# A causal linear-attention stack on eight cores: both 64-token squares of a head in one matmul, the state product on the turned result, one mask operation over four banks

## Chip, cores, metric

The kernel runs on the 8 cores of one Trainium2 chip. Each core has half of one of four sequences: the even cores the first 512 tokens, the odd ones the last 512 (with the first 512 as a prefix, of which only keys and values are formed in the last layer). The metric is the device time of the slowest core in microseconds (us); lower is better.

## What is computed

Six layers of causal linear attention with a feed-forward block on tokens of 128 features, and after them three residual blocks with quantised weights. The part around the change, cut from the reference (16 heads, 8 features a head, `m` = 16 random features):

```
Qp, Kp = phi(q), phi(k)
kv = einsum('bhclm,bhcld->bhcmd', Kc, Vc)
kv_pre = cumsum(kv, axis=2) - kv
scores = where(tril, einsum('bhcim,bhcjm->bhcij', Qc, Kc), 0)
num = einsum('bhcij,bhcjd->bhcid', scores, Vc) + einsum('bhcim,bhcmd->bhcid', Qc, kv_pre)
den = scores.sum(-1) + einsum('bhcim,bhcm->bhci', Qc, ks_pre)
out = num / (den[..., None] + 1e-6)
a = out @ Wo + bo ; h1 = ln(x + a) ; x = ln(h1 + relu(h1 @ W1 + bf1) @ W2 + bf2)
```

The chunk length can be chosen freely: what a query owes to tokens ahead of its chunk comes from the running sum of keys times values (the state) instead of from scores.

## The kernel before

A **task** is 256 tokens of one layer (two chunks of 128, `CPT = 2`); a layer is four tasks, six layers 24, of which 22 are full and two (`P0`, `P1`, the prefix in the last layer) only form keys, values and state. The names below are those of the bank table `STEADY`, which says for each step of TensorE which of the eight PSUM banks it fills and how many iterations it lags behind:

- `QP`, `KP`, `VP`: the projections; `LQK` (`logits`): the features' logits of queries and keys, into banks 0 to 3. ScalarE turns them into `phi_q`, `phi_q_by_parity` (zeros where the row belongs to the other head of a pair) and `phi_k`.
- `SC0`, `SC1` (`scores`, L477 to 504): scores of heads 0 to 7 and 8 to 15, into banks 0 to 3. A chunk is cut into squares of 64 tokens, and the three squares on or below the diagonal are formed.
- VectorE multiplies them by the causal mask (`mask`, L1373 to 1384), a pair of banks and half of the heads at a time: four operations of 1024 elements a partition in a task.
- `AVM`: `attend_chunks` (L506) multiplies masked scores by values, 32 output rows and 128 columns a matmul; `attend_state` (L526) adds the state product in the same banks. ScalarE copies the sum to SBUF (`attn_copy`), `attention_by_token` (L609) turns it (`T`, one bank), VectorE divides numerators by denominators (`divide`), and the result is turned again (`AT`) and projected (`WO`).
- `KT`, `KV`: keys by token, and keys times values (`key_values`, L545), which VectorE adds to the state (`add_state`).
- `HT`, `W1a`, `W1b`, `W2`: the feed-forward block, two tasks behind; `XD`: the next layer's input.

Each engine has its own queue, written out by hand. In iteration `it`, `layers(it)` of TensorE (L699) lays out the attention of task `it - 1`, the feed-forward block of `it - 2`, the scores of `it`, and the projections of `it + 1`; `ITERATIONS` runs from -1 to 18, and `end()` writes out what is left. A step claims its banks (`claim`, `released`): it waits until the last holder's reader has finished. A float32 matmul of the program is two records in the profile; one of float32r is one.

## Time and profile before

| | us |
|---|---|
| median of 3 runs (lowest to highest) | 339.47 (338.87 to 339.53) |
| span of the profiled execution, slowest of 8 cores | 337.4 (all cores 333.4 to 337.4) |
| TensorE matmul busy | 319.4 (95%) |
| VectorE busy | 244.4 (72%) |
| ScalarE busy | 215.7 (64%) |
| GpSimd busy | 155.0 (46%) |

The profiled execution has no time of its own beside its span; the median of the runs is 2.1 us above the span, for what lies around the first and last instruction. Busy is the time in which at least one instruction of the engine ran; several small matmuls can run at once, so what a block of them costs is read from its start to the next block's start. The chain of work that ended last lies on TensorE for 84% of the span and on VectorE for 5%.

### The profile page before, as it was taken

What the parts mean: (1) busy time and instruction counts of PE and PEld (TensorE: products, weight loads), DVE (VectorE), ACT (ScalarE), POOL (GpSimd) and SP (SyncE); (2) the same over time, 40 slices, a digit from 0 to 9 for tenths busy, and PEclk for the clock granted to TensorE, in tenths of its full rate; (3) what the DMA queues carried; (4) which work ended last, traced back from release to release, by engine and by line L of the source; (5) the groups of instructions that cost most, each with busy time, mean ns of one, the idle gap of its engine ahead of it and who ended that gap; (6) DMA issues with size and microseconds to landing.
All of it is one profiled execution on the core that took longest, in us unless ns stands there. A gap on an engine that the chain in (4) does not pass through costs nothing.

```text
span 337.4 us, 15259 instructions; the slowest of 8 cores (333.4 to 337.4 us)
## 1 busy us (share of the span) xinstructions
PE 319.4 (95%) x6409; PEld 269.1 (80%) x6409; DVE 244.4 (72%) x565; ACT 215.7 (64%) x463; POOL 155.0 (46%) x233
## 2 busy tenths in 40 slices
PE   8978999999999999999999999999999997899993
...
DMA packets 4631, 11.00 MB, mean 33 GB/s; under 512 B 652, under 2 KB 2004, under 8 KB 4564
## 3 DMA queue, kind: packets, MB, share of 16 engines
...
q14 instruction: 15, 0.12, 0.1%
...
## 4 chain that ended last, share of the span: by engine, by line
PE 84%; DVE 5%; issue 5%; ACT 4%; POOL 2%; POOLq 0%; DVEq 0%; ACTq 0%
PE banks L520 11%; PE banks L669 11%; PE banks L491 11%; PE banks L591 7%; PE banks L606 7%; PE banks L599 6%; PE banks L649 6%; PE banks L540 4%; PE banks L624 3%; PE banks L568 3%; PE banks L615 3%; PE banks L656 3%; PE banks L556 2%; PE banks L475 2%; PE banks L573 2%
## 5 line engine op out<-in xcount | busy, mean ns | idle before, releaser
L1382 DVE TENSOR_TENSOR scores_masked<-banks,causal 128x1024 f32<-128x1024 f32 x88 | 103.8, 1219 | 24.2 <-PE banks L491 22.4
L1782 POOL TENSOR_TENSOR ln_rstd<-ln_var_eps,minus_half 128x2 f32<-128x2 f32 x22 | 15.5, 705 | 74.7 <-DVE ln_var_eps L1402 74.3
L520 PE MATMUL banks<-scores_masked,v_padded 128*32 128x128 f32 x1408 | 45.3, 274 | 1.6 <-issue 1.2
L669 PE MATMUL banks<-w_ffn,ff_feat 128*128 128x128 f32 x352 | 43.8, 276 | 0.4 <-ACT ff_feat L1138 0.4
L491 PE MATMUL banks<-phi_q_by_parity,phi_k 32*64 32x256 f32 (+1 forms) x1408 | 42.3, 334 | 1.4 <-DVE scores_masked L1382 0.5
L1056 ACT ACTIVATE lines_squares<-banks,b_qk 128x256 f32<-128x256 f32 x92 | 36.1, 474 | 10.4 <-PE banks L573 10.4
L669 PEld LDWEIGHTS banks<-w_ffn,ff_feat 128*128 128x128 f32 x352 | 41.3, 192 | 1.2 <-issue 0.6
L520 PEld LDWEIGHTS banks<-scores_masked,v_padded 128*32 128x32 f32 x1408 | 38.2, 110 | 3.1 <-issue 3.1
L1138 ACT ACTIVATE ff_feat<-banks,tables_by_feature 128x256 f32<-128x256 f32 x88 | 36.7, 479 | 5.5 <-PE banks L656 4.0
L491 PEld LDWEIGHTS banks<-phi_q_by_parity,phi_k 32*64 32x64 f32 x1408 | 27.7, 131 | 12.6 <-issue 4.4
L1073 ACT ACTIVATE phi_q<-banks 128x512 f32<-128x512 f32 x22 | 13.2, 598 | 35.9 <-PE banks L591 35.9
L1066 ACT ACTIVATE phi_q_by_parity<-banks,other_head_bias 128x512 f32<-128x512 f32 x44 | 30.3, 691 | 1.7 <-PE banks L591 1.7
L1786 POOL TENSOR_TENSOR ln_rstd<-ln_var_eps,minus_half 128x2 f32<-128x2 f32 x22 | 15.3, 695 | 33.9 <-DVE ln_var_eps L1410 33.8
L1805 POOL TENSOR_TENSOR x_feat_lo<-x_feat,x_feat_hi 128x256 fp32r<-128x256 f32 x24 | 17.7, 737 | 19.9 <-ACT x_feat L1110 10.1
L649 PE MATMUL banks<-h_feat_hi,w_hi 128*128 128x256 f32 x88 | 26.1, 320 | 0.0
L1455 DVE SCALAR_TENSOR_TENSOR state<-banks,head_parity,state 128x32 f32<-128x32 f32 x84 | 17.2, 246 | 8.4 <-PE banks L556 6.2
L1810 POOL TENSOR_TENSOR h_feat_lo<-h_feat,h_feat_hi 128x256 fp32r<-128x256 f32 x22 | 16.2, 738 | 14.4 <-ACT h_feat L1122 14.4
L649 PE MATMUL banks<-h_feat_hi,w_lo 128*128 128x256 f32 x88 | 22.6, 280 | 0.0
L1430 DVE TENSOR_SCALAR x_normed_cur<-ln_in,ln_stats,ln_rstd 128x128 f32<-128x128 f32 x40 | 12.0, 343 | 13.7 <-POOL ln_rstd L1786 12.9
L1106 ACT ACTIVATE attn_feat<-banks 128x256 f32<-128x256 f32 x22 | 8.5, 385 | 18.9 <-PE banks L606 18.8
L1099 ACT ACTIVATE attn_num_den<-banks,den_eps 128x512 f32<-128x512 f32 x22 | 15.1, 686 | 7.9 <-PE banks L540 6.8
L591 PE MATMUL banks<-lines_squares,w_lines 32*64 32x256 f32 x368 | 17.1, 399 | 3.1 <-DVE scores_masked L1382 1.6
...
## 6 DMA issues: line engine op xcount, KB each, us to landing
...
```

The costliest lines, as they stand in the source:

```text
L491: return nc.tensor.matmul(P[where, g, CH * at:CH * at + CH * (halves.stop - halves.start)], k, q.rearrange("p h a i -> p (h a i)"), start= ...
L520: ins = nc.tensor.matmul(attn_bank(f)[to:to + 32, CH * s:CH * s + CH], VP[:, buf, s, 8 * f + 2 * g + par, :], SM[:, f, g, 1 - s, :, par, : ...
L591: ins = nc.tensor.matmul(logit_banks(t, keys)[to:to + 64, f, :], w.rearrange("p h c -> p (h c)"), QS[rg, t % 2, keys, what, :], start=(wha ...
L599: ins = nc.tensor.matmul(chunks(step, t)[:, s, :], feats[:, CH * s:CH * s + CH], w, start=True, stop=True)
L606: ins = nc.tensor.transpose(chunks(step, t)[:, s, :], tok[:, s, :], IDN[:, :])
L649: nc.tensor.matmul(half(step, t, i), w[:, l % 2, 128 * f:128 * f + 128], HFH[:, buf, :], start=(i == 0 and n == 0), stop=False, skip_group ...
L669: ins = nc.tensor.matmul(chunks("W2", t)[:, s, :], Y[:, t % 2, f, CH * s:CH * s + CH], WD[:, l, f, :], start=(first and s == 0 and f == ti ...
L1056: ins = nc.scalar.activation(QS[:, t % 2, n, what, :], half(step, t), function, bias=BQK[:, LAYERS * n + l:LAYERS * n + l + 1], scale=S_X)
L1066: return nc.scalar.activation(QE[:, t % 2, :, par, :].rearrange("p (f q) i -> p f q i", f=2), logit_banks(t, False).rearrange("p f (q i) - ...
L1138: ins = nc.scalar.activation(Y[:, t % 2, f, :], half(step, t, i), ACT.Relu, bias=column("bf1", t // NBLK * FT + f))
L1382: nc.vector.tensor_tensor(SM[:, f, 2 * pair:2 * pair + 2].rearrange("p g s h a i -> p g s (h a i)"), by_chunk_, MASK[:, :, :, :, :].rearra ...
L1805: nc.gpsimd.tensor_tensor(XL[:, t % 2, :], XT[:, t % NBLK, :], XH[:, t % 2, :].bitcast(F32), ALU.subtract).then_inc(xl_ready, 1)
```

## The change

- Scores are formed for the diagonal 64-token squares alone: 32 matmuls of 128 columns in a task instead of 16 of 256 and 16 of 128, in one run that claims banks 0 to 3 at once (`SC` for `SC0`, `SC1`).
- The mask is one operation of 2048 elements a partition over the four banks instead of four of 1024.
- `attend_squares`: the tokens of both squares of a chunk lie on the 128 partitions, and the values of the two squares in different columns of `VP`, so one matmul (128 rows, 32 stationary columns, 64 moving columns) does both squares of a head. It is 32 matmuls as before, of 64 columns instead of 128, into one bank.
- The square below the diagonal is now owed to the state. The state is kept at each 64 tokens: `key_values` streams 64 columns instead of 32, and VectorE runs `own_sums`, `sums_of_chunks` and two `add_state` operations instead of four.
- The state product comes after the turn: `attention_by_token` writes into banks 0 to 3, and `attend_state` adds to it with `phi_q` (64 tokens) stationary and 32 state columns moving: 32 matmuls instead of 16 of 128 columns. `divide` reads banks 0 to 3, in two multiplications instead of one.
- `VP` is filled by two operations of 64 partitions instead of one. `AVM` and `T` no longer share their step with the state product.
- The orders of all engines are written anew; of TensorE's 27 warm-up matmuls 18 are left. `lora_b_by_rank`, `lora_weights` and two tables (now in the memory of old weights) go ahead of the last two tasks' feed-forward block.

The diff, cut to what the prediction speaks of (indentation shortened, `END`, the queues and the host's order of tokens left out):

```diff
-STEADY = [("AVM", 1, (4, 5)), ("HT", 2, (6,)), ("KT", 0, (7,)), ("SC0", 0, (0, 1, 2, 3)), ("XD", 3, (6,)),
-          ("W1b", 2, (5,)), ("T", 1, (4,)), ("W1a", 2, (7,)), ("VP", -1, (6,)), ("SC1", 0, (0, 1, 2, 3)), ("AT", 1, (4,)),
-          ("QP", -1, (5,)), ("KP", -1, (7,)), ("W2", 2, (6,)), ("WO", 1, (4,)), ("LQK", -1, (0, 1, 2, 3)), ("KV", 0, (7,))]
+STEADY = [("AVM", 1, (4,)), ("HT", 2, (6,)), ("KT", 0, (5,)), ("T", 1, (0, 1, 2, 3)), ("XD", 3, (6,)),
+          ("W1a", 2, (4,)), ("W1b", 2, (7,)), ("AT", 1, (5,)), ("SC", 0, (0, 1, 2, 3)), ("QP", -1, (4,)),
+          ("WO", 1, (6,)), ("KP", -1, (7,)), ("W2", 2, (5,)), ("VP", -1, (4,)), ("LQK", -1, (0, 1, 2, 3)),
+          ("KV", 0, (7,))]
...
-if held is not None and held[0] in ("SC0", "SC1"):
-    eng.wait_ge(scores_masked, 4 * nth(held[1]) - (3 if held[0] == "SC0" else 1) + bank // 2)
-elif held is not None and held[0] == "AVM":
-    eng.wait_ge(o_copied, nth(held[1]))
+if held is not None and held[0] == "SC":
+    eng.wait_ge(scores_masked, nth(held[1]))
+elif held is not None and held[0] == "T":
+    eng.wait_ge(divided, nth(held[1]))
...
     def scores(t, f):
...
+        for s in range(CPT):
+            for g in range(4):
+                rg = slice(32 * g, 32 * g + 32)
+                for h in range(2):
+                    at, to = CH * s + HALF * h, CH * (2 * f + s)
+                    ins = nc.tensor.matmul(P[HALF * h:HALF * h + HALF, g, to:to + CH],
+                                           PK[rg, buf, f, at:at + HALF],
+                                           QE[rg, buf, 4 * f + 2 * s + h].rearrange("p a i -> p (a i)"),
+                                           start=True, stop=True, skip_group_check=True)
+                if f == 1 and s == CPT - 1 and g == 3:
+                    ins.then_inc(scores_full, 1)
...
-    def attend_chunks(t, halves=range(2)):
...
+    def attend_squares(t, part):
+        buf = t % 2
+        if part == 0:
+            if t == 0:
+                pe.wait_ge(col_ready, 1)
+            emptied(pe, "VP", t)
+            claim(pe, "AVM", t)
+            pe.wait_ge(scores_masked, nth(t))
+        for g in (2 * part, 2 * part + 1):
+            for s in range(CPT):
+                for n in range(4):
+                    to, (f, par) = CH * g + HALF * s, divmod(n, 2)
+                    ins = nc.tensor.matmul(whole("AVM", t)[32 * n:32 * n + 32, to:to + HALF],
+                                           VP[:, buf, s, 8 * f + 2 * g + par, :], SM[:, buf, g, f, s, par, :],
+                                           start=True, stop=True, skip_group_check=True)
+        if part == 1:
+            fill("AVM", t, ins)
...
+    def attend_state(t, h):
+        buf = t % 2
+        pe.wait_ge(state_1 if h else state_0, t + 1)
+        at_s = ((1 - buf, 1, NEXT), (buf, 0, NEXT)) if h == 0 else ((buf, 0, LATE), (buf, 1, LATE))
+        for f in range(2):
+            for g in range(4):
+                rg = slice(32 * g, 32 * g + 32)
+                for s, (b, chunk, k) in enumerate(at_s):
+                    if h == 0 and s == 0 and t % NBLK == 0:
+                        continue
+                    at = CH * s + HALF * h
+                    slots = slice(SLOT * h, SLOT * h + SLOT)
+                    ins = nc.tensor.matmul(attended_tokens()[HALF * s:HALF * s + HALF, g, 2 * f:2 * f + 2, slots],
+                                           PQ[rg, buf, f, at:at + HALF], SF[rg, b, chunk, f, :, k, :],
+                                           start=False, stop=True, skip_group_check=True)
+        if h == 1:
+            ins.then_inc(attn_full, 1)
...
-    def key_values(t):
+    def key_values(t, s):
...
+        for f in range(2):
+            for g in range(4):
+                heads = VP[:, t % 2, s, 8 * f + 2 * g:8 * f + 2 * g + 2, :].rearrange("p n x -> p (n x)")
+                ins = nc.tensor.matmul(key_sums(t)[32 * g:32 * g + 32, s, f, :],
+                                       KTK[:, t % 2, s, f, 32 * g:32 * g + 32], heads,
+                                       start=(s == 0 and f == 0), stop=True, skip_group_check=True)
...
     def attention_by_token(t):
         claim(pe, "T", t)
+        emptied(pe, "AVM", t)
+        for g in range(4):
+            ins = nc.tensor.transpose(P[:, g, 0:CH], OS[:, g, :], IDN[:, :])
+        ins.then_inc(o_turned, 1)
...
-    def mask(t, f, pair):
+    def mask(t):
...
+        dve.wait_ge(scores_full, nth(t))
+        nc.vector.tensor_tensor(SM[:, t % 2].rearrange("p g f s a i -> p g (f s a) i"),
+                                P[:, 0:4, :].rearrange("p g (n i) -> p g n i", i=HALF),
+                                MASK[:, :].unsqueeze(1).unsqueeze(1).to_broadcast([128, 4, 4 * CPT, HALF]),
+                                ALU.mult).then_inc(scores_masked, 1)
...
     def divide(t):
+        dve.wait_ge(attn_full, nth(t))
...
+        for h in range(2):
+            ins = nc.vector.tensor_tensor(AK[:, h, :].rearrange("p (g n d) -> p g n d", g=4, d=DH),
+                                          attended_tokens()[:, :, :, SLOT * h:SLOT * h + DH],
+                                          den[:, :, :, h].unsqueeze(3).to_broadcast([128, 4, 4, DH]), ALU.mult)
+        ins.then_inc(divided, 1)
...
+    def own_sums(t):
+        full(dve, "KV", t)
+        if t == 0:
+            dve.wait_ge(par_ready, 1)
+        else:
+            dve.wait_ge(state_1, t)
+        nc.vector.tensor_tensor(KVS[:, :, :, :, :, :].rearrange("p s f a h c -> p (s f) a (h c)"),
+                                key_sums(t).rearrange("p s f (a x) -> p (s f) a x", a=2),
+                                PARM[:, :].unsqueeze(1).unsqueeze(3).to_broadcast([128, 2 * CPT, 2, 32]),
+                                ALU.mult).then_inc(drained[banks_of("KV", t)[0]], 1)
+    def sums_of_chunks(t):
+        emptied(dve, "KV", t)
+        both = KVS[:, :, :, :, :, :].rearrange("p s f a h c -> p (s f a) h c")
+        nc.vector.tensor_tensor(both[:, :, NEXT, :], both[:, :, NEXT, :], both[:, :, LATE, :], ALU.add) \
+            .then_inc(sums_ready, 1)
+    def add_state(t, s):
+        buf = t % 2
+        own = KVS[:, s].rearrange("p f a h c -> p (f a) h c")
+        to = SF[:, buf, s].rearrange("p f a h c -> p (f a) h c")
+        if s == 0:
+            dve.wait_ge(sums_ready, t + 1)
+            attended(dve, t - 2)
+            start = SF[:, 1 - buf, 1]
+        else:
+            dve.wait_ge(state_0, t + 1)
+            attended(dve, t - 1)
+            start = SF[:, buf, 0]
+        if s == 0 and t % NBLK == 0:
+            ins = nc.vector.tensor_copy(to, own)
+        else:
+            ins = nc.vector.tensor_tensor(to, own, start.rearrange("p f a h c -> p (f a) h c")[:, :, NEXT, :]
+                                          .unsqueeze(2).to_broadcast([128, 4, 2, SLOT]), ALU.add)
+        ins.then_inc(state_1 if s else state_0, 1)
```

TensorE's queue over one steady iteration, from the second product to the scores. `L520` is `attend_chunks`, `L540` `attend_state`, `L556` `key_values`, `L491` `scores`. Before:

```order
L669 MATMUL banks<-w_ffn,ff_feat 128x128 x8
L599 MATMUL banks<-w_attn,attn_feat 128x128 x2
L591 MATMUL banks<-lines_squares,w_lines 64x256 x8
L591 MATMUL banks<-lines_squares,w_squares 64x256 x8
L556 MATMUL banks<-v_padded,phi_k_tok 32x32 x16
L520 MATMUL banks<-scores_masked,v_padded 32x128 x32
L606 MATMUL banks<-identity,h_normed 128x128 x2
L624 MATMUL banks<-identity,phi_k 128x128 x4
L540 MATMUL banks<-phi_q,state 32x128 x16
L491 MATMUL banks<-phi_q_by_parity,phi_k 64x256 x8
L491 MATMUL banks<-phi_q_by_parity,phi_k 64x128 x8
```

and now (`L528` is `attend_squares`, `L626` the turn, `L550` `attend_state`, `L567` `key_values`):

```order
L680 MATMUL banks<-w_ffn,ff_feat 128x128 x4
L612 MATMUL banks<-w_attn,x_feat 128x128 x2
L603 MATMUL banks<-lines_squares,w_lines 64x256 x8
L603 MATMUL banks<-lines_squares,w_squares 64x256 x8
L567 MATMUL banks<-v_padded,phi_k_tok 32x64 x16
L680 MATMUL banks<-w_ffn,ff_feat 128x128 x4
L528 MATMUL banks<-scores_masked,v_padded 32x64 x32
L619 MATMUL banks<-identity,h_normed 128x128 x2
L635 MATMUL banks<-identity,phi_k 128x128 x4
L626 MATMUL banks<-identity,attn_num_den 128x128 x4
L550 MATMUL banks<-state,phi_q 64x2x16 x32
```

Half of the second product moved between `KV` and `AVM`; the turn stands ahead of the state product; the scores (`L506 ... 64x128 x32`) follow as one block after both first products and the turn of the divided result.

TensorE's queue around the first task's scores, before:

```order
L475 MATMUL banks<-identity 128x128 x3
L491 MATMUL banks<-phi_q_by_parity,phi_k 64x256 x8
L491 MATMUL banks<-phi_q_by_parity,phi_k 64x128 x8
L599 MATMUL banks<-w_attn,x_feat 128x128 x2
L475 MATMUL banks<-identity 128x128 x3
L491 MATMUL banks<-phi_q_by_parity,phi_k 64x256 x8
L491 MATMUL banks<-phi_q_by_parity,phi_k 64x128 x8
```

and now:

```order
L619 MATMUL banks<-identity,x_normed 128x128 x2
L506 MATMUL banks<-phi_q_by_parity,phi_k 64x128 x32
L580 MATMUL banks<-x_feat_hi,w_qk_hi 128x256
L580 MATMUL banks<-x_feat_hi,w_qk_lo 128x256
L585 MATMUL banks<-x_feat_lo,w_qk_hi 128x256
```

One block of scores stands where two stood, and the projections follow it at once.

VectorE's queue over one steady iteration, before:

```order
L1455 SCALAR_TENSOR_TENSOR state<-banks,head_parity,state 128x2x16 x4
L1418 TENSOR_SCALAR h_normed<-ln_in,ln_stats,ln_rstd 128x128 x2
L1316 BN_STATS ln_stats<-ln_in 128x6
L1410 TENSOR_SCALAR ln_var_eps<-ln_stats 128x2
L1430 TENSOR_SCALAR x_normed_cur<-ln_in,ln_stats,ln_rstd 128x128 x2
L1382 TENSOR_TENSOR scores_masked<-banks,causal 128x1024 x2
L1389 RECIPROCAL den<-banks 128x32
L1393 TENSOR_TENSOR attn_tok<-banks,den 128x256
L1469 TENSOR_TENSOR v_padded<-banks,layer_rows 128x16x2x8
L1382 TENSOR_TENSOR scores_masked<-banks,causal 128x1024 x2
```

and now:

```order
L1430 TENSOR_SCALAR ln_var_eps<-ln_stats 128x2
L1470 TENSOR_TENSOR key_sums_own<-key_sums_own 128x8x16
L1489 TENSOR_TENSOR state<-key_sums_own,state 128x128 x2
L1450 TENSOR_SCALAR x_normed_cur<-ln_in,ln_stats,ln_rstd 128x128 x2
L1407 RECIPROCAL den<-banks 128x32
L1412 TENSOR_TENSOR attn_tok<-banks,den 128x128 x2
L1398 TENSOR_TENSOR scores_masked<-banks,causal 128x2048
L1504 TENSOR_TENSOR v_padded<-banks,layer_rows 64x32x8 x2
```

The division now stands ahead of the mask of the next task, and both stand behind the normalisation `L1450`, which waits for GpSimd.

## Rows read from the trace of the kernel before

**Rows 1.** First part of the page, busy time, share and instructions of each engine

```profile
PE 319.4 (95%) x6409; PEld 269.1 (80%) x6409; DVE 244.4 (72%) x565; ACT 215.7 (64%) x463; POOL 155.0 (46%) x233
```

**Rows 2.** Span and mean granted TensorE clock, by core

```profile
core 6: 337.4 us, clock 0.997
```

**Rows 3.** Busy time by stretches of the same execution (us, engines, clock, DMA)

```profile
95.00:144.00 49.00, 48.91 (x1104) 41.73 (x1103) 38.21 (x85) 36.07 (x78) 25.63 (x36) 1.00 0.09 30
...
272.00:290.00 18.00, 15.67 (x373) 12.93 (x372) 12.52 (x29) 12.33 (x26) 7.04 (x10) 1.00 0.01 3
290.00:303.00 13.00, 11.24 (x242) 8.05 (x233) 8.39 (x18) 4.46 (x10) 2.88 (x4) 1.00 0.01 3
```

**Rows 4.** TensorE in order of time, one period (start us, length us, group)

```profile
130.48 1.95 PE L669 MATMUL banks<-w_ffn,ff_feat 128*128 128x128 f32 x16
132.26 0.61 PE L599 MATMUL banks<-w_attn,attn_feat 128*128 128x128 f32 x4
132.80 0.69 PE L591 MATMUL banks<-lines_squares,w_lines 32*64 32x256 f32 x16
133.28 0.64 PE L591 MATMUL banks<-lines_squares,w_squares 32*64 32x256 f32 x16
133.85 0.46 PE L556 MATMUL banks<-v_padded,phi_k_tok 128*32 128x32 f32 x32
134.13 1.97 PE L520 MATMUL banks<-scores_masked,v_padded 128*32 128x128 f32 x64
136.03 0.44 PE L606 MATMUL banks<-identity,h_normed 128*128 128x128 f32 x2
...
136.84 0.67 PE L540 MATMUL banks<-phi_q,state 32*32 32x128 f32 x32
137.43 0.91 PE L491 MATMUL banks<-phi_q_by_parity,phi_k 32*64 32x256 f32 x32
138.27 0.44 PE L606 MATMUL banks<-identity,x_normed_cur 128*128 128x128 f32 x2
...
142.76 1.95 PE L669 MATMUL banks<-w_ffn,ff_feat 128*128 128x128 f32 x16
```

**Rows 5.** TensorE in order of time, a gap in the attention product

```profile
160.52 1.07 PE L520 MATMUL banks<-scores_masked,v_padded 128*32 128x128 f32 x30 [0.54 <-issue]
```

**Rows 6.** Groups of VectorE by line (count, busy us, mean ns, idle before)

```profile
L1382 DVE TENSOR_TENSOR scores_masked<-banks,causal 128x1024 f32<-128x1024 f32 x88 | 103.8, 1219 | 24.2 <-PE banks L491 22.4
...
L1393 DVE TENSOR_TENSOR attn_tok<-banks,den 128x256 f32<-128x256 f32 x22 | 9.3, 424 | 0.8
...
L1389 DVE RECIPROCAL den<-banks 128x32 f32<-128x32 f32 x22 | 7.7, 349 | 4.5 <-PE banks L615 4.5
```

**Rows 7.** ScalarE: the sum's copy by line, and phi of one task in time

```profile
L1099 ACT ACTIVATE attn_num_den<-banks,den_eps 128x512 f32<-128x512 f32 x22 | 15.1, 686 | 7.9 <-PE banks L540 6.8
...
35.02 0.60 ACT L1073 ACTIVATE phi_q<-banks 128x512 f32<-128x512 f32 x1 [0.80 <-PE banks L591]
...
36.56 0.70 ACT L1066 ACTIVATE phi_q_by_parity<-banks,other_head_bias 128x512 f32<-128x512 f32 x1
```

**Rows 8.** TensorE in order of time, start of the program and last LQK of the loop

```profile
15.37 1.01 PE L491 MATMUL banks<-phi_q_by_parity,phi_k 32*64 32x256 f32 x32 [0.36 <-ACT phi_q L1073]
...
22.54 0.69 PE L591 MATMUL banks<-lines_squares,w_lines 32*64 32x256 f32 x16 [1.20 <-DVE scores_masked L1382]
...
33.80 0.69 PE L591 MATMUL banks<-lines_squares,w_lines 32*64 32x256 f32 x16 [1.12 <-ACT lines_squares L1056]
...
244.61 1.23 PE L591 MATMUL banks<-lines_squares,w_lines 32*64 32x256 f32 x12
```

**Rows 9.** TensorE in order of time, the last attention task (O1)

```profile
285.47 0.69 PE L591 MATMUL banks<-lines_squares,w_lines 32*64 32x256 f32 x16 [0.35 <-DVE scores_masked L1382]
...
297.12 1.08 PE L520 MATMUL banks<-scores_masked,v_padded 128*32 128x128 f32 x32 [0.39 <-DVE scores_masked L1382]
...
302.25 0.71 PE L599 MATMUL banks<-w_attn,attn_feat 128*128 128x128 f32 x4
```

730 lines of the change are left out of this document (329 added, 401 removed).

## The prediction

> **What bounds the kernel now.** I read the page first: TensorE is busy for 95% of the span [rows 1], at the full clock [rows 2], VectorE for 72%. A share says nothing of stages, so the windows come next: in a steady stretch of 49 us TensorE is busy 48.91 us, while in 272 to 303 us, where the last tasks have no neighbour to hide behind, it stands idle 4.1 of 31 us [rows 3]. So the loop is bound by what TensorE is given, and the start and the end partly by waits. Then the order of time on TensorE, where blocks follow without a gap and each block's price is read from its start to the next start [rows 4]. One period is 142.76 - 130.48 = 12.28 us. The blocks that the change touches: `KV` 134.13 - 133.85 = 0.28, `AVM` 136.03 - 134.13 = 1.90, state 137.43 - 136.84 = 0.59, scores 138.27 - 137.43 = 0.84 and a second block like it, 1.68. Together 4.45 us of 12.28. Gaps that no engine causes ("issue") lie in some of the attention products, as ahead of 160.52 [rows 5]. They would be there afterwards too; the change has more records (343 program matmuls, two each), and I keep the gaps as they are.
>
> **The change on TensorE, one period.**
> - `AVM`: 64 records now as before, of 64 columns instead of 128. Before, 1.90 us / 64 = 29.7 ns a record; `KV`, with the same 32 stationary columns and 32 moving ones, 0.28 / 32 = 8.8 ns [rows 4]. On the line between them 64 columns take 15.7 ns, so 1.00 us: -0.90. Bounds: 0.56 (8.8 ns) and 1.90 (no gain).
> - `KV`: 32 records of 64 columns, 15.7 ns, 0.50 us: +0.22. Bounds 0.28 and 0.95.
> - Scores: the block's 0.84 us holds 16 records of 256 columns and 16 of 128. `LQK` shows 16 of 256 with the same stationary shape in 133.28 - 132.80 = 0.48 us, 30 ns each [rows 4]. At half of that, 15 ns, the other 16 take 0.24, and 0.12 is left for changing the shape of the tiles at the block's end. Now 64 records of 128 columns and one such end: 0.96 + 0.12 = 1.08, so -0.60. Upper bound 64 x 22.5 ns (the remaining 0.36 us / 16) = 1.44.
> - State: 32 records of 128 columns become 64 of 32, in eight tiles at once. The nearest row is `KV`'s 8.8 ns, which has 32 columns too: 0.56 + 0.12 = 0.68, +0.09. Bounds: it could gain (64 records at half of 8.8, 0.40), or keep the old 0.59 / 32 = 18.4 ns, 1.18.
> - Half of the second product now stands between `KV` and `AVM`, which had one tile shape: two more changes of shape, +0.24. The turn `T`, the projections and the feed-forward block keep their count.
>
> Sum: -0.90 + 0.22 - 0.60 + 0.09 + 0.24 = **-0.95 us** of TensorE's work, 11.33 us a period.
>
> On the state product a rule speaks against the change. The trace's narrowest matmuls run at 8.8 ns because four tiles overlap [rows 4]. The Trainium skill (TensorEngine Tiling (Array Packing), Instruction Overhead) says that each matmul has about 60 cycles of overhead, so that a free size of 1 costs what 60 does, and advises against taking a tiling factor from a dimension that is already small. By that page, 60 cycles at 2.4 GHz being 25 ns and taken one after the other, the state block would be an estimated 1.6 us, and the period would gain nothing. The `KV` row is a third of it at 32 columns, so I keep the row; what the rule would do here is the third rival.
>
> **What else moves.** The mask: 1219 ns for 1024 elements and 424 ns for an operation of 256 [rows 6] give 1.035 ns an element, so 2048 take 2.28 us; four of 1219 were 4.88. VectorE gets 2.60 us back a task, and less than 1 us of it goes to the second multiplication of `divide`, the second half of `VP` and the sums. VectorE had 38.21 / 4 = 9.55 us of work in a period [rows 3] and falls to about 8. That is worth nothing by itself, since VectorE was not the bound; what counts is that one operation of 2.28 us now stands between all scores and `LQK`, which shares banks 0 to 3. TensorE has `QP`, `WO`, `KP`, half of `W2` and `VP` to do meanwhile: a projection product each for 0.4, 0.54 [rows 4] twice, 0.9, so 2.8 us against 2.28 + 0.2 of hand-over. It is covered by 0.3.
>
> The new ring is `LQK` - phi - copy - `T` - state - `divide` - scores - mask - `LQK`, all through banks 0 to 3. Its terms: 1.05 (`LQK`, 132.80 to 133.85), 2.24 for phi (35.02 to 37.26) and 0.69 for the copy [rows 7], at most 0.54 for `T`, 0.68, for the division 0.35 + 2 x 0.3, scores 1.08, mask 2.28, and six hand-overs at an estimated 0.15: 10.4 us. With 11.33 us of work TensorE stays the bound, by 0.9 us. But three edges are thin: the copy ends some 0.15 us after `HT` and `KT`, which cover it; the two `add_state` end at about the time when `T` does, behind the feed-forward sum's statistics; and `XD` waits for a normalisation that waits for GpSimd. I charge **0.25 us** a period for them. If this cover goes, the price is the lateness of the latest of the three, in full. Net -0.70.
>
> **The whole.**
> - Start: the mask's first half now ends at 15.37 + 1.08 + 0.15 + 2.28 = 18.9 instead of the four operations with a block of scores between; `LQK` stood at 22.54 behind 1.20 us of waiting for the mask [rows 8]. -3.6, and +0.5 since four warm-up matmuls come ahead of the first projections: -3.1. The nine warm-up matmuls that go filled waits and are worth nothing more.
> - From the first to the second of these `LQK` 11.26 us [rows 8], without a feed-forward block; the ring with its edges gives 10.6: -0.7.
> - 17 periods from 33.80 to 244.61, 12.40 each [rows 8]: 17 x -0.70 = -11.9.
> - End: `L2` and `L3` -0.95 each, since TensorE is full there: -1.9. From `LQK` of `O1` at 285.47 to its `WO` at 302.25 [rows 9] lie 16.8 us with waits for two masks; ring terms as above, twice through the turn, give some 15.3: -1.5. `O0` gives -0.5. The quantised weights' products, moved ahead, -0.5, as the chain behind them lies on VectorE and GpSimd. Together -4.4.
>
> Sum -20.1: span 337.4 [rows 2] - 20.1 = 317.3. The median of the runs stands 2.1 us above the span of the profiled execution, so **319.4 us**.
>
> **Rivals.**
> 1. *Waits on the ring eat the loop's gain.* For: it is only 0.9 us short of TensorE's work, and VectorE is strictly in order, so `divide` and the mask stand behind `L1450`, which waits for GpSimd. Against: ScalarE and VectorE have 2 to 3 us of slack in a period. If each period loses the whole 0.70, start and end remain: 337.4 - 8.2 + 2.1 = 331.3.
> 2. *Slower: small matmuls do not get cheaper.* The change needs 224 records in the four blocks for 160. They took 4.45 us; with 0.24 for shapes it breaks even at 4.21 / 224 = 18.8 ns a record, and I count on 14.5. If the rate stays at the scores' 0.84 / 32 = 26.2 ns, the blocks take 5.87 + 0.24, +1.66 a period, over some 20 periods +33, less 5 for start and end: 337.4 + 33 - 5 + 2.1 = 367.5. For: three of the four blocks ran above 18 ns. Against: they had 128 columns or more, and `KV` with 32 ran at 8.8.
> 3. *The state product alone pays the fixed price*, 26.2 ns for each of 64 records, 1.68 us instead of 0.68: +1.0 a period, +20 over 20: 339.4, no change. This is the skill's rule above in the numbers of this trace.
>
> **How the numbers follow.** Forecast 0.74, rival 1 0.15, rival 2 0.05, rival 3 0.06. The forecast's own range is 311 (no waits, -4.3, and the state block at 0.5, -3.6) to 326 (scores at 22.5 ns a record, +0.36 a period). To leave out no more than 2 in 10 the range goes on to rival 1: 311 to 331.5. What a measurement here can tell from no change is 0.2%, 0.7 us. Faster: 0.74 + 0.15 + a third of rival 3, 0.91; same 0.02; slower 0.05 and the rest of rival 3, 0.07.
>
> **What would show it.** In the profile after: the attention product's block near 1.0 us, scores near 1.1, `KV` 0.5, state 0.7, each from start to next start; the period of TensorE near 11.6; a mask of 2.28 us; the first task's second `LQK` near 19.5. The forecast is wrong in its sizes if the state block is over 1.2 us, and in its mechanism if TensorE is idle over 0.7 us a period ahead of `T`, the state product or `LQK`.

## The result, and the profile after

The changed kernel takes 343.8 us (median of 7 runs, 341.2 to 348.5), the kernel before on the same chip 338.9: a ratio of 1.0116, interval [1.0078, 1.0154]. It is **slower by 1.2%**, where 5.9% less was forecast, and lies outside the range. The ratio leaves out the slowest of the seven (348.5 us, a slow run in which core 5 fell far behind at a lower clock, and the one that was profiled); the other six have a median of 343.0 us.

Span and mean granted TensorE clock of the changed kernel, three of its eight cores:

```profile
core 0: 336.9 us, clock 0.996
...
core 5: 346.7 us, clock 0.965
core 6: 335.7 us, clock 0.985
```

Core 0 kept the full clock. Held against core 6 of before [rows 2], on which the prediction was built, it has 336.9 us for 337.4. But core 6 was the slowest of the eight before, and it had lost time in a way that is not the kernel's: its matmuls ahead of the first `LQK` took up to 1.7 times as long as elsewhere. Four warm-up matmuls, eight records, on core 6 and then on core 2 of before (start us, length us):

```profile
9.80 1.74 PE L475 MATMUL banks<-identity 128*128 128x128 f32 x8
```

```profile
8.62 1.05 PE L475 MATMUL banks<-identity 128*128 128x128 f32 x8
```

What slowed them is open, since the granted clock of that stretch reads 1.00 on both cores. The first `LQK` of core 6 starts at 11.47 us, that of the others at 9.35 to 10.29. Hence the table gives the pair of cores and the median over all eight. By stages, from the starts of the first `LQK` of each (core 6 before from [rows 8, 9]):

| stage | core 6 before | core 0 after | change | median before | median after | change | forecast |
|---|---|---|---|---|---|---|---|
| start to second `LQK` | 22.54 | 19.20 | -3.3 | 20.96 | 19.43 | -1.5 | -3.1 |
| to the third | 11.26 | 10.75 | -0.5 | 11.26 | 10.76 | -0.5 | -0.7 |
| 17 periods | 210.81 | 210.78 | 0.0 | 210.8 | 209.9 | -0.9 | -11.9 |
| to `LQK` of `O1` | 40.86 | 42.03 | +1.2 | 40.0 | 41.9 | +1.9 | |
| `O1`, to its `WO` | 16.78 | 16.98 | +0.2 | 16.5 | 17.0 | +0.5 | |
| to the end of the span | 35.15 | 37.16 | +2.0 | 35.2 | 38.0 | +2.8 | last three: -4.4 |
| span | 337.4 | 336.9 | -0.5 | 335.1 | 337.2 | +2.1 | -20.1 |

So the loop gave almost nothing, the start half of what was forecast, and the end took more than both gave. In the loop the cores lie at 210.5 to 211.9 us before and at 208.7 to 211.2 after (core 5: 215.0).

TensorE in order of time, core 0 after: the boundaries of these stages and the waits at the end (start us, length us; idle before it in brackets):

```profile
19.20 0.69 PE L603 MATMUL banks<-lines_squares,w_lines 32*64 32x256 f32 x16 [0.15 <-issue]
...
29.95 0.69 PE L603 MATMUL banks<-lines_squares,w_lines 32*64 32x256 f32 x16 [0.44 <-DVE scores_masked L1398]
...
240.73 0.69 PE L603 MATMUL banks<-lines_squares,w_lines 32*64 32x256 f32 x16
...
282.76 0.69 PE L603 MATMUL banks<-lines_squares,w_lines 32*64 32x256 f32 x16 [0.79 <-DVE scores_masked L1398]
...
290.32 0.63 PE L626 MATMUL banks<-identity,attn_num_den 128*128 128x128 f32 x4 [1.38 <-DVE scores_masked L1398]
...
296.11 0.63 PE L626 MATMUL banks<-identity,attn_num_den 128*128 128x128 f32 x4 [0.90 <-ACT attn_num_den L1117]
...
299.74 0.61 PE L612 MATMUL banks<-w_attn,attn_feat 128*128 128x128 f32 x4
...
315.00 0.71 PE L813 MATMUL banks<-identity,x_tok 128*128 128x128 f32 x4 [2.70 <-DVE x_tok L1612]
```

The turns of `O0` and `O1` waited 0.34 and 0.31 us before; now it is 1.38, behind one mask over four banks, and 0.90, behind one copy. `O1` still gets to its `WO` sooner, by 0.8 us in the median of the cores and by 2.0 on core 4 (297.66 for 299.64), but the next chain, VectorE's and GpSimd's `x_tok`, is not ready: TensorE waits 2.70 us at 315.00, where it waited 0.17 before. On core 4 that `x_tok` is there at 312.9 us after and at 313.0 before, so all of the 2.0 us are lost. Part of it lies in the orders written anew: GpSimd's two operations on `h_bias_tok` of `O1` start at 305.79 instead of 302.98, and the normalisation that VectorE runs beside them takes 1.54 us, where it took 0.61. Core 4 after, then before:

```profile
305.93 1.54 DVE L1597 SCALAR_TENSOR_TENSOR x_tok<-phi_k_tok,ln_rstd,layer_rows 128x128 f32<-128x128 f32 x2 [0.39 <-POOL ln_rstd L1826]
```

```profile
306.38 0.61 DVE L1560 SCALAR_TENSOR_TENSOR x_tok<-phi_k_tok,ln_rstd,layer_rows 128x128 f32<-128x128 f32 x2 [0.40 <-POOL ln_rstd L1786]
```

No run has the old order at the end, so how much of the 2.0 us this is stays open. Behind the wait of 2.70 us core 0 kept its clock (37.16 us to the end); core 4 had 0.82 and 0.84 in the ten microseconds around it, and the seven cores other than core 0 took 37.8 to 38.6 us.

One period of core 0 after, the answer to [rows 4]:

```profile
130.26 0.66 PE L567 MATMUL banks<-v_padded,phi_k_tok 128*32 128x64 f32 x32
130.85 1.16 PE L680 MATMUL banks<-w_ffn,ff_feat 128*128 128x128 f32 x8
131.94 1.10 PE L528 MATMUL banks<-scores_masked,v_padded 128*32 128x64 f32 x64
132.97 0.44 PE L619 MATMUL banks<-identity,h_normed 128*128 128x128 f32 x2
133.25 0.60 PE L635 MATMUL banks<-identity,phi_k 128*128 128x128 f32 x4
133.94 0.63 PE L626 MATMUL banks<-identity,attn_num_den 128*128 128x128 f32 x4
134.50 0.86 PE L550 MATMUL banks<-state,phi_q 32*64 32x32 f32 x64
135.29 0.44 PE L619 MATMUL banks<-identity,x_normed_cur 128*128 128x128 f32 x2
...
137.31 1.21 PE L506 MATMUL banks<-phi_q_by_parity,phi_k 32*64 32x128 f32 x64
138.45 0.39 PE L580 MATMUL banks<-x_feat_hi,w_qk_hi 128*128 128x256 f32 x1
...
139.89 1.05 PE L680 MATMUL banks<-w_ffn,ff_feat 128*128 128x128 f32 x8
140.78 0.61 PE L612 MATMUL banks<-w_attn,x_feat 128*128 128x128 f32 x4
141.31 0.69 PE L603 MATMUL banks<-lines_squares,w_lines 32*64 32x256 f32 x16
```

Each block's price is start to next start: `KV` 0.59, `AVM` 1.03, state 0.79, scores 1.14. The half of `W2` with `AVM`, a block of narrow tiles, behind it costs 131.94 - 130.85 = 1.09, the other half, with wide tiles behind it, 140.78 - 139.89 = 0.89. Between `KT` and `T` lie 0.69 us; the keys' four turns need 0.44 of them (experiment 2), and the rest is a wait too short to be marked, for ScalarE's copy, which ends at 133.80:

```profile
133.11 0.69 ACT L1117 ACTIVATE attn_num_den<-banks,den_eps 128x512 f32<-128x512 f32 x1 [0.44 <-PE banks L528]
```

The mask's end is as close. In 13 of 16 periods of this core `LQK` starts 0.36 or 0.37 us behind it (0.77 before), as in this one, where the mask ends at 153.37:

```profile
151.08 2.29 DVE L1398 TENSOR_TENSOR scores_masked<-banks,causal 128x2048 f32<-128x2048 f32 x1 [2.34 <-PE banks L506]
```

```profile
153.06 0.61 PE L612 MATMUL banks<-w_attn,x_feat 128*128 128x128 f32 x4
153.74 0.69 PE L603 MATMUL banks<-lines_squares,w_lines 32*64 32x256 f32 x16
```

Now the clock. Stretches of core 5 after (us, busy of each engine, clock, DMA share, GB/s), then TensorE of that core around the third:

```profile
12.00:24.00 12.00, 9.34 (x219) 6.88 (x210) 7.14 (x17) 7.38 (x16) 2.45 (x4) 0.72 0.01 3
...
172.00:180.00 8.00, 6.28 (x143) 5.38 (x142) 2.79 (x7) 5.30 (x14) 4.44 (x7) 0.96 0.27 70
180.00:184.00 4.00, 4.00 (x47) 3.43 (x46) 2.02 (x4) 1.00 (x3) 0.00 (x0) 0.65 0.00 0
...
320.00:328.00 8.00, 5.30 (x21) 4.35 (x20) 6.09 (x24) 0.75 (x2) 3.72 (x5) 0.67 0.00 0
```

```profile
175.50 0.65 PE L506 MATMUL banks<-phi_q_by_parity,phi_k 32*64 32x128 f32 x18
177.78 0.96 PE L506 MATMUL banks<-phi_q_by_parity,phi_k 32*64 32x128 f32 x46 [1.64 <-issue]
179.12 0.81 PE L612 MATMUL banks<-w_attn,attn_feat 128*128 128x128 f32 x4
...
180.37 1.91 PE L680 MATMUL banks<-w_ffn,ff_feat 128*128 128x128 f32 x8
```

The eight records of `W2` that take 0.89 us elsewhere need 1.7 here: that is 1.2 GHz instead of 2.4. Ahead of the fall TensorE stood still for 1.64 us. The other falls of this core follow waits too: 1.56 us at 274.65, 0.90 at 304.49 (with 1.38 at 297.15) and 2.70 at 323.38. In the first stretch it had waited too (0.76 us at 13.38, 0.96 at 15.22 on core 0, where the clock held). Over the timed runs but the slowest the mean clock over cores is 0.998 before and 0.986 after; the mean span of a core rose from 335.2 to 338.2 us, and the span of the slowest core, which sets the time, from 336.8 to 341.1.

### The profile page after: what moved, and what is told of

Read it like the earlier page. It is cut to its first block, busy times and chain, and to the rows that moved or that the text cites. A ratio compares the mean times of both kernels' runs of the same rounds, so it can differ in the third digit from the quotient of the medians.

```text
span 346.7 us, 16498 instructions; the slowest of 8 cores (335.5 to 346.7 us)
## 1 busy us (share of the span) xinstructions
PE 312.6 (90%) x7095; PEld 264.9 (76%) x7095; DVE 218.1 (63%) x545; ACT 213.6 (62%) x463; POOL 154.7 (45%) x225
## 4 chain that ended last, share of the span: by engine, by line
PE 68%; DVE 13%; issue 9%; POOL 5%; ACT 3%; POOLq 0%; DVEq 0%; ACTq 0%
PE banks L680 9%; PE banks L506 7%; PE banks L603 6%; PE banks L612 6%; PE banks L660 5%; PE banks L619 5%; PE banks L528 4%; PE banks L580 4%; PE banks L550 4%; PE banks L667 3%; PE banks L626 3%; PE banks L567 2%; PE banks L635 2%; PE banks L487 2%; POOL ln_rstd L1822 2%
## 5 line engine op out<-in xcount | busy, mean ns | idle before, releaser
L1398 DVE TENSOR_TENSOR scores_masked<-banks,causal 128x2048 f32<-128x2048 f32 x22 | 50.4, 2291 | 52.1 <-PE banks L506 52.0
L680 PE MATMUL banks<-w_ffn,ff_feat 128*128 128x128 f32 x352 | 48.9, 284 | 0.0
L506 PE MATMUL banks<-phi_q_by_parity,phi_k 32*64 32x128 f32 x1408 | 28.4, 280 | 5.7 <-issue 3.3
L1826 POOL TENSOR_TENSOR ln_rstd<-ln_var_eps,minus_half 128x2 f32<-128x2 f32 x22 | 15.3, 695 | 37.8 <-DVE ln_var_eps L1430 37.7
L1845 POOL TENSOR_TENSOR x_feat_lo<-x_feat,x_feat_hi 128x256 fp32r<-128x256 f32 x24 | 17.5, 729 | 30.7 <-ACT x_feat L1129 17.0
L506 PEld LDWEIGHTS banks<-phi_q_by_parity,phi_k 32*64 32x64 f32 x1408 | 22.1, 131 | 10.4 <-issue 7.3
L1504 DVE TENSOR_TENSOR v_padded<-banks,layer_rows 64x256 f32<-64x256 f32 x48 | 20.2, 422 | 14.1 <-PE banks L612 13.8
L528 PE MATMUL banks<-scores_masked,v_padded 128*32 128x64 f32 x1408 | 26.6, 223 | 1.4 <-issue 1.3
L1084 ACT ACTIVATE phi_q_by_parity<-banks,other_head_bias 128x512 f32<-128x512 f32 x44 | 27.8, 686 | 0.0
L528 PEld LDWEIGHTS banks<-scores_masked,v_padded 128*32 128x32 f32 x1408 | 21.9, 111 | 5.5 <-issue 3.3
L1850 POOL TENSOR_TENSOR h_feat_lo<-h_feat,h_feat_hi 128x256 fp32r<-128x256 f32 x22 | 16.5, 748 | 19.2 <-ACT h_feat L1140 19.2
L1438 DVE TENSOR_SCALAR h_normed<-ln_in,ln_stats,ln_rstd 128x128 f32<-128x128 f32 x44 | 14.1, 362 | 10.4 <-POOL ln_rstd L1822 10.4
L1334 DVE BATCH_NORM_STATS2 ln_stats<-ln_in 128x6 f32<-128x256 f32 x44 | 19.1, 433 | 1.4
```

What stands on the lines that cost most here:

```text
L506: ins = nc.tensor.matmul(P[HALF * h:HALF * h + HALF, g, to:to + CH], PK[rg, buf, f, at:at + HALF], QE[rg, buf, 4 * f + 2 * s + h].rearrang ...
L528: ins = nc.tensor.matmul(whole("AVM", t)[32 * n:32 * n + 32, to:to + HALF], VP[:, buf, s, 8 * f + 2 * g + par, :], SM[:, buf, g, f, s, par ...
L680: ins = nc.tensor.matmul(chunks("W2", t)[:, s, :], Y[:, t % 2, f, CH * s:CH * s + CH], WD[:, l, f, :], start=(first and s == 0 and f == ti ...
L1084: return nc.scalar.activation(QE[:, t % 2, :, par, :].rearrange("p (f q) i -> p f q i", f=2), logit_banks(t, False).rearrange("p f (q i) - ...
L1398: nc.vector.tensor_tensor(SM[:, t % 2].rearrange("p g f s a i -> p g (f s a) i"), P[:, 0:4, :].rearrange("p g (n i) -> p g n i", i=HALF), ...
L1504: ins = nc.vector.tensor_tensor(VP[rows_, t % 2].rearrange("p s n x -> p (s n) x")[:, :, SLOT * h:SLOT * h + DH], chunks("VP", t)[rows_].r ...
```

## Experiments

All ratios are to the kernel before, timed on the same chip. Edits are to the changed kernel unless said.

**1. Idle-time matmuls put back.**

```diff
                     claim(pe, "T", t)
+                    if t in (L2, L3, O0, O1):
+                        keep_warm(6, 0)
...
+                    keep_warm(24, 2)
                     h_feat(0)
```

and 6 at each of three waits of iterations 0 and 1, 10 ahead of `key_values(O1, 0)`.

> The changed kernel with idle-time matmuls on the identity added where TensorE waits at the start and in the last tasks: 18 in the first two iterations, 6 ahead of each of the last four turns, 10 ahead of KV of O1, 24 ahead of the first h_feat. Theory A (the part of the loss that differs from core to core is TensorE's clock falling after its idle stretches): the granted clock is 0.99 or more on nearly all cores, the spread of the spans shrinks to 2 us, and the time is 340 to 341 us. Theory B (the clock falls because of the narrow matmuls inside the loop, whatever the idle time): the clock stays at 0.98 to 0.99 on several cores and the time stays at 343 to 344 or rises by the added 5 us of matmuls.

Measured: 350.7 us, ratio 1.036 [1.032, 1.040], mean clock 0.996. The clock came back, the time went up by 7 us. I had sized them wrongly: `keep_warm(24)` shows as a group of records of some 0.11 us each, two to a call, 5.2 us for a wait of 2.70. Not all of the 7 us is that: `O1` to its `WO` takes 19.85 us for 16.98, the last stretch 1.4 more, but the 17 periods, where nothing was added, take 209.7 to 216.7 us, with one wait for issue of 2.9 us on core 1.

**2. The turn without its wait.**

```diff
-                    emptied(pe, "AVM", t)
+                    src = t if prior(t) is None else prior(t)
+                    emptied(pe, "AVM", src)
```

with `attn_num_den` in two buffers.

> The changed kernel in which the turn T reads the copy of the task before (two buffers), so that nothing waits for ScalarE's copy between AVM and T; the output is then that of shifted sums. Theory A (the loop stays bound by TensorE, and this wait is a part of its period): KT to T falls from 0.69 to about 0.35 us and the period from 12.1 to some 11.8, 17 x 0.33 = 5.6 us in the loop. Theory B (the ring through banks 0 to 3 is the bound): the same time turns up ahead of LQK or of the state product, and the period stays.

Measured: 339.0 us, 1.0016 [0.9990, 1.0042]. `KT` to `T` fell from 0.69 to 0.44 us in every period, 4.3 us over 17. The 17 periods took 206.3 to 209.0 us, 207.8 in the mean of the cores for 210.5 (209.8 without core 5), so half to two thirds of it was kept and the rest came back elsewhere in the loop; with the same edge in the first and last tasks the whole gain is some 4 us (343.0 to 339.0), for one hidden edge. Theory A held in the main.

**3. `W2` in one piece again.**

```diff
                         second_product(it - 2, "W1b", (2, 3))
+                        second_product(it - 2, "W1a", (0, 1))
...
                         key_values(it, 1)
-                    if full_task(it - 2):
-                        second_product(it - 2, "W1a", (0, 1))
```

> The changed kernel with the second half of W2 back beside the first half, so that KV and AVM follow each other in one tile shape. Theory A (shapes): the 0.20 us of the change of shape after W2's second half goes, and the period falls by 0.2 us. Theory B (ring): this half of W2 covers ScalarE's work on the logits; without it KT or T starts some 0.5 to 0.9 us later after LQK, and the period rises by 0.2 to 0.6 us.

Measured: 363.8 us, 1.075 [1.069, 1.081]. TensorE's longest waits in the loop, core 1 (us in total, times, longest):

```profile
PE banks L619 <- DVE h_normed L1437: 14.2, 17, 1.0
PE banks L619 <- DVE x_normed_cur L1449: 11.1, 16, 1.4
```

The half of `W2` covers the normalisations of `h` and `x`, not the mask: both fell bare, for more than the piece is long. The direction held for the theory that its place is cover; the 17 periods took 230.8 to 233.0 us, some 1.3 us more each, where 0.2 to 0.6 was expected.

**4. The kernel before without its nine warm-up matmuls of iteration 0**, three of such calls out:

```diff
-                    if it == 0:
-                        keep_warm(3, WARM_LATER)
```

> The kernel before without the nine warm-up matmuls of iteration 0. Theory A (as the prediction had it, they only filled waits): clock and time as before, 1.000. Theory B (they held the clock through the first waits): some cores show a lower clock between 12 and 35 us, and the time is 0.3 to 1% above.

Measured: 339.6 us, 1.0038 [1.0013, 1.0062], mean clock 0.987. Core 2, and under it core 6 of the kernel before, same stretch:

```profile
16.00:24.00 8.00, 5.93 (x97) 3.84 (x101) 5.38 (x11) 1.77 (x5) 1.06 (x2) 0.61 0.01 2
```

```profile
16.00:24.00 8.00, 6.27 (x146) 4.74 (x132) 6.33 (x11) 1.87 (x6) 2.12 (x3) 1.00 0.01 2
```

Theory B held. Nine matmuls that filled waits kept the clock up, and their loss is worth 1.3 us. It costs more than that at first, since the third `LQK` stands at 33.6 to 36.5 us instead of 31.5 to 33.8; the 17 periods behind it then take 208.8 to 210.5 us instead of 210.5 to 211.9, and why they do is not shown.

**5. ScalarE's copy in two halves**, so that two turns start at the first.

```diff
-                    emptied(pe, "AVM", t)
+                    pe.wait_ge(half_copied, nth(t))
                     for g in range(4):
+                        if g == 2:
+                            emptied(pe, "AVM", t)
```

> The changed kernel with ScalarE's copy of the squares' result (0.69 us, one instruction of 512 columns) made in two of 256 columns, so that the first two of the four turns start when the first half is there. Theory W (TensorE never rests in the period, and its 0.25 us wait for the copy between the turn of the keys and the turn of the result is paid whole): that interval falls from 0.69 to about 0.45 us, T to state is unchanged, 20 periods by 0.2 us are 4 to 5 us, and the waits of 0.65 and 0.90 us at the turns of L2 and O1 lose some 0.3 us each: 338.5 to 340 us. Theory R (the round over the mask and the shared banks sets the period): the same time comes back as a wait ahead of the scores or of the logits, and it stays at 343.8.

Measured: 338.9 us, 1.0003 [0.9971, 1.0035], as theory W wanted. `KT` to `T` on core 0:

```profile
132.16 0.60 PE L637 MATMUL banks<-identity,phi_k 128*128 128x128 f32 x4
132.64 0.71 PE L628 MATMUL banks<-identity,attn_num_den 128*128 128x128 f32 x4
```

It gives some 4 us (343.0 to 338.9), as experiment 2 does, and brings the changed kernel level with the one before.

**6. Idle-time matmuls no longer than the waits**: 4, 3 and 4 calls in iterations 0 and 1, 3, 5 and 3 in three turns, 10 ahead of `h_feat(0)`.

> The changed kernel with idle-time matmuls again, now no more than the waits hold (each call is two records of some 0.11 us): 4 ahead of the scores and 3 ahead of the logits of iteration 0, 4 ahead of the keys' turn of iteration 1, 3, 5 and 3 in the turns of L2, O0 and O1, 10 ahead of the first h_feat, where TensorE waited 2.70 us. Theory C (the waits cost twice, once themselves and once by the lower clock behind them): granted clock at 0.995 or more on most cores and 338 to 340 us. Theory C- (the added matmuls cost as much as the clock gives): 343 to 345 us. With warm_back (about 45 such calls more, 350.7 us) the difference between the two then is the price of matmuls that outlast their wait: 7 to 11 us.

Measured: 343.7 us, 1.016 [1.011, 1.020], mean clock 0.995. Theory C- holds: the clock came back and the time did not. The stage from `LQK(O1)` to `WO(O1)` shows the trade: the changed kernel needs 17.0 us on six cores and 18.5 on the two whose clock fell there, this one 18.1 on all eight.

**7. All layers' weights loaded early.**

```diff
-                    sp.wait_ge(state_0, t + 1)
+                    if t >= TASKS - 7:
+                        sp.wait_ge(state_0, t + 1)
```

> The changed kernel with the weights of the later layers loaded without waiting for the first state product of an earlier task, so that these transfers lie early. Theory D (the gaps of 0.3 to 1.1 us in which TensorE waits for nothing that the profile shows come from weight transfers that take the DMA engines): they move or go, mean period nearer to the median sum of 12.08, 340 us or less. Theory D- (they belong to the instruction stream, 2 per 8 periods before as after): they stay where they are in the loop, and the time at 343 to 345 us.

Measured: 346.6 us, 1.023 [1.020, 1.026]. Both theories hit in part. In the loop only these waits for issue are left on core 5; under them those of the changed kernel's core 5, 5.4 us:

```profile
PE banks L604 <- issue: 0.8, 4, 0.2
```

```profile
PE banks L506 <- issue: 2.7, 3, 1.6
...
PE banks L528 <- issue: 1.3, 4, 0.5
...
PE banks L612 <- issue: 1.1, 1, 1.1
```

Core 5 is the extreme of the changed kernel, though. Over all eight cores the waits for issue fell from 1.0 to 5.4 us (mean 2.5) to 0.4 to 2.3 (mean 1.3), so half is gone and half stays, and the 17 periods from 208.7 to 215.0 us (mean 210.5) to 205.8 to 208.0 (mean 207.0). But the stage ahead of them grew from 10.8 to 11.7 us to 15.7 to 18.8, and the clock fell to 0.973.

**8. Two of the state product's 32 matmuls kept** (four of its 64 records; the expectation counted records as matmuls).

```diff
+                                if not (f == 1 and g == 3 and s == 1):
+                                    continue
                                 ins = nc.tensor.matmul(attended_tokens()[HALF * s:HALF * s + HALF, g, 2 * f:2 * f + 2, slots],
```

> The changed kernel with two of the 64 matmuls of the state product per task kept and the other 62 left out, so that the attention holds the squares' part alone for most tokens. Theory W (TensorE's own work is the period): 62 by about 12 ns are 0.73 us less in each of 22 tasks, 16 us, less what falls into waits for the copy and the mask: 328 to 333 us. Theory R (the round over mask, squares, copy, turn, state, division and scores sets the period): the state is on that round too, but the mask's 2.3 us and its waits then show: AVM or SC with waits of 0.3 us or more ahead of them in every period, and 334 us or more.

Measured: 334.3 us, one run. The periods' median on core 0 fell from 12.28 to 11.82 us and the state block from 0.79 to 0.53, not to the 0.05 that four records would need: what follows is `XD`'s wait for `x_normed_cur` (at 142.26 us it starts 0.06 us behind VectorE's last operation on it). The 30 matmuls are worth 0.26 us on the path. Neither theory is met as stated: no wait ahead of `AVM` or the scores came up, and what stopped the gain is the chain of normalisations.

**9. A copy ahead of each mask**, 0.69 us on VectorE, result unused.

```diff
                     dve.wait_ge(scores_full, nth(t))
+                    nc.vector.tensor_copy(PAUSE[:, t % 2, :], P[:, 0, :])
```

> The changed kernel with a copy of one scores bank (128 x 512, its result unused) on VectorE ahead of each mask operation, some 0.6 us, so that the mask ends that much later. Theory W (TensorE's work sets the period and the mask has room before the squares need it): the period stays near 12.1 to 12.3 us and the time near 343.8. Theory R (the mask's end sets it): every period grows by up to 0.6 us, seen as a wait ahead of AVM or of the logits, 350 us or more. Between them: the growth per period is 0.6 us less the room that the mask has; in the run without the state product the period fell by only 0.26 us of the 0.7 removed, and other waits came up, so I expect a room of 0.2 to 0.5 us and 345 to 351 us.

Measured: 359.0 us, one run. `VP` to `LQK` grew from 0.68 to 1.28 us, the commonest period from 12.07 to 12.65:

```profile
PE banks L604 <- DVE scores_masked L1400: 11.7, 17, 1.0
```

Of 0.69 us the period paid 0.58. The mask had a room of 0.1 us at most, less than the 0.2 to 0.5 that I expected and than the 0.3 of the prediction, and likely none: `LQK` starts 0.36 or 0.37 us behind the mask's end here as in the changed kernel. The total rose by 16 us: 9 of it in the 17 periods (means of the cores), and 2.8 between `LQK` and `WO` of `O1`.

**10 and 11. Experiment 5 with the layers' 512 KB transfers in halves**, half a period apart, and the same with idle-time matmuls at four waits.

```diff
-                    sp.dma_start(WFD[:, l], w_ffn[l]).then_inc(ffn_in[l], 16)
+                    for k in range(2):
+                        if k == 0:
+                            after_state(NBLK * l - 4)
+                        else:
+                            sp.wait_ge(scores_full, nth(NBLK * l - 3))
+                        sp.dma_start(WFD[:, l, k], w_ffn[l, :, k]).then_inc(ffn_in[l], 16)
```

> The kernel copy_in_two (ScalarE's copy in two halves) with the 512 KB transfers of each later layer (w_ffn, layer_rows) issued in halves, half a period apart. Theory D (a large transfer holds up the instruction stream, and TensorE's waits for nothing but issue, of 0.5 to 1.6 us, lie behind them; with all loads early these were gone and the 17 periods took 4 us less, while the start took 5 us more): the long periods of 13 to 14 us fall to below 12.7, the 17 periods from some 208.7 to 206 us, 336 to 338 us in all. Theory D- (the amount moved counts, not the size of a piece): the same total in more and smaller gaps, 339 us as copy_in_two.

> copy_spread with 3 idle-time matmul calls at each of three waits of the first two iterations and 10 ahead of the first h_feat. Theory C (the granted clock falls after stretches with waits, and filling just these restores it): clock 0.995 or more and 1 to 3 us less than copy_spread. Theory C- (as warm_fit against the changed kernel: higher clock, same time): within 1 us of copy_spread.

Measured: 344.2 us, 1.020 [1.012, 1.028], and 346.1 us, 1.022 [1.017, 1.027]. The 17 periods took 205.6 to 207.0 us (205.8 to 209.2 with the idle-time matmuls), as Theory D wanted, though experiment 5 alone has 205.7 to 209.0, so that spreading gave 0.9 us in the mean; the total was 5 us worse than experiment 5. Core 3 at the end of the loop, by stretches and in order of time:

```profile
236.00:240.00 4.00, 3.93 (x87) 3.12 (x87) 3.10 (x8) 1.93 (x4) 1.31 (x3) 1.00 1.07 279
240.00:244.00 4.00, 0.83 (x47) 0.67 (x47) 2.56 (x10) 1.17 (x2) 1.38 (x2) 0.97 0.46 90
244.00:252.00 8.00, 6.63 (x185) 5.51 (x185) 1.27 (x4) 2.77 (x6) 0.56 (x1) 0.50 0.01 4
```

```profile
245.14 0.69 PE L538 MATMUL banks<-scores_masked,v_padded 128*32 128x64 f32 x17 [4.31 <-issue]
```

The last layer's rows and four transfers for the end of the program met at 234 to 240 us at 279 GB/s. TensorE, with nothing to wait for that the profile shows, stood still for 4.31 us, and then ran at half clock for 8. The profile has instruction transfers among the DMA queues (q8, 0.05 MB of them in 225 to 245 us on this core); that TensorE's instructions came late because of the burst is the likely reading, and not shown. Filling waits elsewhere did not help that.

**12 to 14. The transfers for the end spread as well**: with experiment 10 (all_spread), with experiment 5 alone (copy_tail), and everything on the kernel before (before_spread).

```diff
                 sp.dma_start(QI[:, :, :], q_int).then_inc(q_in, 16)
+                sp.wait_ge(scores_full, nth(TASKS - 6))
                 sp.dma_start(QSB[:, :], q_scales_b).then_inc(q_in, 16)
+                after_state(TASKS - 6)
                 sp.dma_start(LA[:, :, :], lora_a).then_inc(q_in, 16)
+                after_state(TASKS - 5)
```

> copy_spread with the four transfers for the end of the program (q_int, q_scales_lora_b, lora_a, q_bias_rows, 1.3 MB, issued within 2 us) also spread over two periods. In copy_spread the 17 periods took 206 us as Theory D wanted, but behind this burst TensorE waited 2.3 to 4.3 us for nothing but issue at 242 to 245 us and ran at half clock behind that, which cost 2 to 7 us. Theory D: both go, LQK(19) to LQK(O1) is at 41 to 42 us, 334.5 to 337.5 us in all, below before. Theory D-: gaps of the same sum elsewhere, 339 us or more.

> copy_in_two with only the four transfers for the end spread, those of the layers as before. Theory D: nothing in the 17 periods (208.7 us), up to 1 us less behind them, 338 to 339 us; its distance to all_spread is what halving the layers' transfers gives, 2 to 3 us. Theory D-: 339 us, and all_spread the same.

> The kernel before, its matmuls and everything else untouched, with the same spread of the layers' and the end's transfers as all_spread. Its 17 periods held three gaps of 0.26 to 0.54 us for issue and three periods some 0.65 to 0.95 us longer than the rest. Theory D: these go, 336.5 to 338.5 us. Theory A (the changed kernel, with more instructions in less time, is hurt more by the transfers than the kernel before, so that part of the loop gain went there): before_spread gains less over before (0 to 1 us) than all_spread over copy_in_two (2 to 4 us). Theory A-: both gain the same.

Measured: 340.0 us, 1.0047 [1.0020, 1.0074]; 339.3 us, 1.0013 [0.9989, 1.0038]; 339.5 us, 1.0016 [0.9996, 1.0037]. In all_spread the 17 periods took 204.8 to 207.5 us, the shortest of all, yet the total missed Theory D: cores at a clock of 0.965 and 0.971 needed 339.0 and 338.7 us, the others 332.0 to 336.5. The halved loads are worth 0.6 us in the loop (206.8 us in the mean in copy_tail, 206.2 in all_spread), not 2 to 3. Neither kernel gains from spreading. Theory A, that the changed kernel loses more to transfers, is not shown: before_spread did gain nothing, but all_spread gained nothing over experiment 5 either.

No version here that computes the whole result beats the kernel before.

## Why the prediction was wrong

The forecast lies 24 us below the result. By the medians over the cores, the loop accounts for 11.0 of it (-11.9 forecast, -0.9 measured), the end for 9.6 (-4.4 forecast, +5.2 measured), the start for 1.8 (-3.8 forecast, -2.0 measured), and the slowest core's greater distance from the median for the last 2. On the pair of core 6 and core 0 the start looks right, -3.9, but that is luck: the prediction took its start from the one core whose matmuls there were slow. From the first to the second `LQK` it had the mechanism: 10.9 us became 7.7, with a mask of 2.29 us for the forecast 2.28. Ahead of the first `LQK`, where it charged 0.5, the median core lost 1.5: four warm-up calls take 0.91 us (7.22 to 8.13 on core 0), and the values' projection now waits 0.67 us for ScalarE.

**The sum per period, -0.95 us, measured -0.70.** By medians over the loop, core 6 before and core 0 after: `AVM` -0.86 (-0.90 forecast), scores -0.54 (-0.60), `KV` +0.30 (+0.22), state +0.20 (+0.09), the split `W2` +0.20 (+0.24). The rate for small matmuls, which decides the sign, was near: 16 ns a record at 64 columns and 18 at 128, for 15.7 and 15. The state block took 0.79 us, 12 ns a record, so my 8.8 ns was too low. The Trainium skill's rule (TensorEngine Tiling (Array Packing), Instruction Overhead) of about 60 cycles for each matmul, which the prediction applied to the 64 records, gives an estimated 1.6 us, and the trace does not agree; applied to the 32 matmuls of the program it gives 0.8. But `KV` before, with 16 matmuls in 0.28 us, 17.5 ns each, stays under the 25 ns of that rule in either count. Rivals 2 and 3 did not happen. (The four blocks had 192 records before, not the 160 of rival 2; no sum uses that number.)

**The charge for thin edges, +0.25 us, was the step that failed first**: everything beside the five terms above measured +0.49. I listed the copy ahead of `T` as covered by `HT` and `KT` with 0.15 us of lateness at most; it was 0.25 (experiment 2). `VP` waits 0.14 us for the mask, where I had 0.3 to spare: I took 0.2 us for the hand-overs around the mask, and it starts 0.18 us behind the scores and releases `LQK` only 0.36 behind its end. Those two make 0.39. The remaining 0.1 is shapes: `T` and `AT` grew by 0.21 and 0.12, since blocks of narrow tiles follow them now, while `KT` and `WO` lost such a follower and fell by 0.09 and 0.18; I had counted the changes of shape for `W2` alone. The block medians add up to 12.29 and 12.08 us, -0.21 a period, a third of the forecast 0.70.

**"I keep the gaps as they are" failed next.** The periods' mean did not fall on this pair of cores, 12.40 in both, and by 0.05 in the median of the cores. Longer periods took the rest: the waits marked on TensorE add up to 1.9 to 3.0 us of the loop before and to 3.4 to 5.2 after (7.5 on core 5). Half of the increase is for issue (0.9 to 2.0 us before, 1.0 to 3.1 after, 5.4 on core 5), half for the other engines, VectorE above all. Half of the waits for issue lie behind weight transfers, since they go when the loads go (experiment 7), and with the loads and the end's transfers spread and the copy in two the periods do reach 12.04 to 12.21 (experiment 12). Why these gains never reach the total is only partly shown: where transfers bunch, the loss comes back larger, and the clock falls behind it.

**"Nine warm-up matmuls ... worth nothing more" was wrong.** In the kernel before they are worth 1.3 us (experiment 4). But their loss does not explain the rest: with idle-time matmuls in the waits, the clock was 0.995 and the time the same (experiment 6). The forecast never asked what new waits would do to the clock at all.

**The end** was reckoned by adding savings of TensorE where TensorE was not the last to arrive. It missed by 9.6 us in the median, nearly as much as the loop. The mask over four banks leaves no piece to start on, the turns of `O0` and `O1` wait 1.38 and 0.90 us, the 2.70 us at `h_feat(0)` hand back to VectorE's chain what `O1` had won, and the clock falls behind that wait on seven cores. Moving the weights' products ahead, -0.5 forecast, bought nothing seen.

**Rival 1** had the right place and too soft a price. The ring was reckoned at 10.4 us against 11.33 of work, with the mask's edge covered. But a mask that ends 0.69 us later makes each period 0.58 longer (experiment 9), so that edge has no room. A second chain is as close: without most of the state product the period would not go below 11.8, since `XD` then waits for the normalisation of `x` (experiment 8). That it would also take back the start's gain at the end, and leave the result slower, no case of mine said; the slower side had only rival 2, by a mechanism that did not occur. The signs that the prediction named would not have found the failure: the state block stayed under 1.2 us, and the waits ahead of `T`, the state product and `LQK` make 0.39 us a period, not 0.7. What stays open is how the loss of single cores splits between the clock and waits for issue (over the timed runs the slowest core lies 2.9 us behind the mean after and 1.6 before): no run took the one away and left the other.
